# A recurrent recommender on one core: groups of rows begin a body sooner, and the matmul engine adds the last stage's biases

## What was changed

There are four parts. `Plan` lets the second group begin a body sooner, where its place allows, and the third group begin in the first group's last body, which so becomes two blocks wide (`WIDE_1`). Where both blocks are in the second recurrence (`plain`: SOFT_4 and REST), TensorE writes the biases into the banks ahead of the seeds, by a bf16 product of three bf16 parts of each bias with a constant; sigmoid then takes no bias operand, and `m_t` and the sum into `bank_n` become plain tensor_tensor instructions. SOFT_4 has the same mode in both blocks and is no longer cut in two per instruction. GpSimd copies the indices of two units of rows in one instruction. The copies of scores in two-block bodies take both steps' columns in one instruction per group.

```diff
+    def plain(self):
+
+
+        return self.modes == (AA, AA)
...
 ALONE = Phase((GG,), False, S, 0, S, 0, first=("x1",), second=("x2",))
 ALONE_FIRST = replace(ALONE, att_before=0, second=("x22",))
-ALONE_RESET = replace(ALONE, reset=((1, 0),))
-ALONE_LAST = replace(ALONE, first=("x3",))
-SOFT_1 = Phase((GG, GG), False, 2 * S, 0, S, 0, first=("x3",), reset=((0, 0),), soft=0)
+ALONE_RESET = replace(ALONE, reset=((1, 0),), second=("x22",))
+ALONE_BOTH = replace(ALONE, name="both")
+ALONE_LAST = replace(ALONE, second=("x2", "x3a"))
+WIDE_1 = Phase((GG, GG), False, 2 * S, 0, S, 0, first=("x3",), second=("x2",), turns=(3, 5))
+SOFT_1 = Phase((GG, GG), False, 2 * S, 0, 2 * S, 0, first=("x3",), reset=((0, 0),), soft=0)
 MIX_2 = Phase((AG, AG), True, 2 * S, 0, 2 * S, 0, first=("x3",), second=("x22",))
 MIX_2_LAST = replace(MIX_2, second=())
 SOFT_2 = Phase((AG, AG), True, 2 * S, 2, 2 * S, 0, first=("x3", "x4"), reset=((0, 1), (1, 0)), soft=1)
 MIX_3 = Phase((AG, AG), True, 2 * S, 2, 2 * S, 2, first=("x3",), second=("x4",))
-SOFT_3 = Phase((AG, AG), True, S, 2, 2 * S, 2, first=("x4",), reset=((1, 1),), soft=2)
+SOFT_3 = Phase((AG, AG), True, S, 2, 2 * S, 2, first=("x4",), reset=((1, 1),), soft=2, turns=(2, 4))
 MIX_4 = Phase((AG, AA), True, S, 2, S, 2, first=("x4",))
-SOFT_4 = Phase((AG, AA), True, 0, 2, S, 2, reset=((1, 0),), soft=3)
+SOFT_4 = Phase((AA, AA), True, 0, 2, S, 2, reset=((1, 0),), soft=3)
 REST = Phase((AA, AA), True, 0, 0, 0, 0)
...
-                n1 = larger(eng, "n1", (n[0] + (UN - 1)) >> 3, 8, 8, BODIES)
+                n1 = larger(eng, "n1", (n[0] + (UN - 1)) >> 3, 9, 9, BODIES)
                 n2, n3, n4 = [larger(eng, f"n{g + 1}", (n[g] + (UN - 1)) >> 3, 1, 1, BODIES) for g in range(1, NG)]
-                s2 = larger(eng, "s2a", n1 * 2 - n2 * 2, (n1 + 5) >> 1, 6, 2 * BODIES)
-                self.s2 = smaller(eng, "s2", s2, n1 - 2, 6, BODIES - 2)
-                self.before = larger(eng, "before", self.s2 - 1, 5, 5, BODIES - 3)
-                e2 = larger(eng, "e2", self.s2 + n2, n1 + 3, 11, 2 * BODIES)
-                e3 = larger(eng, "e3", n1 + n3, e2 + 2, 13, 2 * BODIES + 2)
-                e4 = larger(eng, "e4", e2 + 1 + n4, e3 + 2, 15, 3 * BODIES + 1)
+                s2 = larger(eng, "s2a", n1 * 2 - n2 * 2, (n1 + 4) >> 1, 6, 2 * BODIES)
+                self.s2 = smaller(eng, "s2", s2, n1 - 3, 6, BODIES - 3)
+                self.before = larger(eng, "before", self.s2 - 1, 5, 5, BODIES - 4)
+                e2 = larger(eng, "e2", self.s2 + n2, n1 + 3, 12, 2 * BODIES)
+                e3 = larger(eng, "e3", n1 - 1 + n3, e2 + 2, 14, 2 * BODIES + 2)
+                e4 = larger(eng, "e4", e2 + 1 + n4, e3 + 2, 16, 3 * BODIES + 1)
...
-            loop(ALONE, plan.s2, e[0] - 1)
-            one(ALONE_LAST, eng.snap(e[0] - 1), SOFT_1)
+            loop(ALONE_BOTH, plan.s2, e[0] - 2)
+            one(ALONE_LAST, eng.snap(e[0] - 2), WIDE_1)
+            one(WIDE_1, eng.snap(e[0] - 1), SOFT_1)
             one(SOFT_1, e[0], MIX_2)
...
+        def has_bias(phase, u):
+
+
+            return phase.plain and not (phase is SOFT_4 and u < 2)
...
-            groups_in = {ALONE: (0, 1), ALONE_FIRST: (0, 1), ALONE_RESET: (0, 1), ALONE_LAST: (0, 1),
+            groups_in = {ALONE: (0, 1), ALONE_FIRST: (0, 1), ALONE_RESET: (0, 1), ALONE_BOTH: (0, 1),
+                         ALONE_LAST: (0, 1), WIDE_1: (0, 1, 2),
...
+
+            def entry_of(uses, unit):
+
+                return unit * 4 if isinstance(unit, int) else held(pool, "entry", unit * 4, 0, TABLE - 4 * len(uses))
+
+            def stage(uses, g, at):
+
+                f, n = uses[0][0], len(uses)
+                for k, use in uses:
+                    if not (isinstance(use, int) and use == 1):
+                        pool.wait_ge(s_pair[k], (use - 1) * 64)
+                nc.gpsimd.tensor_copy(stage_idx[:, f:f + n, :].rearrange("p f k -> p (f k)"),
+                                      table[:, g, bass.ds(at, 4 * n)]).then_inc(s_stage[f], 1)
...
+                    if key == "x3" and phase is WIDE_1:
+                        own = larger(pool, "own", body - e[0], 1, 1, 2)
+                        out += [(((5, 1),), 2, own, "x3", 0), (((4, 2),), 2, 2, "x3", 1), (((5, 2),), 2, 3, "x3", 2)]
+                    elif key == "x3":
+                        n = since(pool, plan, phase, body, 0) + 2
                         unit = n * 2
                         if phase is SOFT_1:
-                            unit = larger(pool, "second", (body - e[0] + 1) * 2, 2, 2, 4)
-                        out += [(4 + k, 2, unit + k, n + 1, "x3", n) for k in (0, 1)]
+                            unit = larger(pool, "third", (body - e[0] + 2) * 2, 4, 4, 6)
+                        out += [(((4, n + 1), (5, n + 1)), 2, unit, "x3", n + 1)]
...
                         pool.wait_ge(s_turned[key], free)
+                    f, use = uses[0]
                     pool.wait_ge(s_stage[f], use)
-                    if k + 1 < len(seq):
-                        stage(*seq[k + 1][:4])
-                    else:
-                        stage(*ahead[:4])
-                    fetch(f)
+                    next_uses, next_g, unit = (seq[k + 1] if k + 1 < len(seq) else ahead)[:3]
+                    entry_at = entry_of(next_uses, unit)
+                    same = uses[0][0] == next_uses[0][0]
+                    for n in range(len(uses)):
+                        if n == len(uses) - 1 and not same:
+                            stage(next_uses, next_g, entry_at)
+                        fetch(uses[n][0])
+                    if same:
+                        stage(next_uses, next_g, entry_at)
...
+            def turn_own():
+
+                pe.wait_ge(s_filed["x3"], 2)
+                pe.wait_ge(s_pair[5], 64)
+                nc.tensor.transpose(turn_bank[:, 0:P], fetched[:, 5, :, :].rearrange("p k d -> p (k d)"),
+                                    ident[:, :]).then_inc(s_turned["x3"], 1)
...
+            def begin_with_bias(to, g, n):
+
+                k = {R_: 0, Z_: 1, N_: 2}[g]
+                mm(to[:, 0:n * 2 * P], bias_t[:, :], pick[:, k:k + n, :].rearrange("p k d -> p (k d)"), start=True,
+                   stop=True, skip_group_check=True)
+
             def seed(to, phase, g, x_of):
 
+                biased = phase.plain
+                if biased and g != N_:
+                    begin_with_bias(to, g, 1)
...
-                    mm(out_, gw[:, 6 * mode + g, :], x, start=n == 0, stop=True, skip_group_check=True)
+                    mm(out_, gw[:, 6 * mode + g, :], x, start=n == 0 and not biased, stop=True,
+                       skip_group_check=True)
...
+                pe.wait_ge(s_parts, 1)
+                nc.tensor.transpose(bank_1[:, P:2 * P], part_col[:, :, :].rearrange("p k d -> p (k d)"),
+                                    ident[:, :]).then_inc(s_partt, 1)
...
+                        if phase is WIDE_1 and u in (2, 4):
+                            pe.wait_ge(s_filed["x3"], 2 + u // 2)
...
                         seed(bank_z[1 - q], into, Z_, x_of)
+                        if into.plain:
+                            begin_with_bias(bank_n[1 - q], N_, 2)
...
+                    if u == 0 and phase is WIDE_1:
+                        turn_own()
+                    if u == phase.turns[0] and phase.first:
+                        if phase is WIDE_1:
+                            pe.wait_ge(s_filed["x3"], 4)
                         if phase in copied:
...
-            def gate(to, phase, src, lo, g, by_tanh):
+            def gate(to, phase, src, lo, g, by_tanh, biased):
 
 
                 for mode, at, width in phase.parts:
                     x = src[:, lo + at:lo + at + width]
-                    if by_tanh:
+                    if by_tanh and biased:
+                        last = A(to[:, at:at + width], x, ACT.Tanh, scale=0.5)
+                    elif by_tanh:
                         c = 4 * mode + g
                         last = A(to[:, at:at + width], x, ACT.Tanh, bias=half_col[:, c:c + 1], scale=0.5)
+                    elif biased:
+                        last = A(to[:, at:at + width], x, ACT.Sigmoid)
                     else:
                         last = A(to[:, at:at + width], x, ACT.Sigmoid, bias=bias(mode, g))
...
+                    if u in (0, 1) and phase is WIDE_1:
+                        act.wait_ge(s_turned["x3"], 2)
+                        file_one(2, 0, own, u).then_inc(s_filed["x3"], 1)
...
+            v.memset(pick[:, :, :], 0.0)
+            link(v.memset(part_col[:, :, :], 0.0))
+            for k in range(4):
+                last = v.memset(pick[k * E:k * E + 3, k, :], 1.0)
+            left = bias_col[:, 4 * AA:4 * AA + 4]
+            for part in range(3):
+                link(v.tensor_copy(part_b[:, :], left))
+                last = v.tensor_copy(part_col[:, :, part], part_b[:, :])
+                if part < 2:
+                    link(last)
```

(109 more changed lines are left out.)

84 lines of the change are left out of this document (46 added, 38 removed).

## What the kernel has to compute

```python
# B, T, E = 256, 200, 32; D = 64; lengths run from 1 to 200
x = emb[hist_item].reshape(B, T, D)

def gru(h, x_t, valid):                 # first recurrence, one step
    i_r, i_z, i_n = split(x_t @ wih.T + bih)
    h_r, h_z, h_n = split(h @ whh.T + bhh)
    r, z = sigmoid(i_r + h_r), sigmoid(i_z + h_z)
    n = tanh(i_n + r * h_n)
    return where(valid, (1 - z) * n + z * h, h)

# scores of every state by a small network of two layers, softmax over the T steps:
att = softmax(where(t < length, mlp([q, h_t, q - h_t, q * h_t]), -1e9))

def augru(h, h_t, a_t, valid):          # second recurrence, one step, own weights and biases
    ...                                 # r, n as above, z = a_t * sigmoid(i_z + h_z)
    return where(valid, (1 - z) * h + z * n, h)

# the last state, the target's and other embeddings go through a norm and three dense layers
```

## The kernel as it stood

| what | value |
|---|---|
| median of 3 runs | 1042.27 us |
| the profiled execution, its own time | 1040.67 us |
| its span in the profile | 1038.9 us |
| PE busy (TensorE) | 950.5 us, 91% |
| DVE busy (VectorE) | 745.3 us, 72% |
| ACT busy (ScalarE) | 539.6 us, 52% |
| POOL busy (GpSimd) | 545.2 us, 52% |
| `n_t` instructions, one per step | 416, which is 52 bodies of 8 |
| chain that ended last, by engine | PE 65%, DVE 17%, ACT 7%, issue 5%, POOL 2% |

### Its profile

The page is one execution under the profiler, slowest core; times in us unless marked ns, Lnnn a source line. Parts: engine busy times, 40 slices in busy tenths (PEclk is TensorE's granted clock), DMA queues, the critical chain, the costliest instruction groups (busy, mean ns, idle before and its releaser), DMA issues.

```text
span 1038.9 us, 24272 instructions
## 1 busy us (share of the span) xinstructions
PE 950.5 (91%) x6079; PEld 809.3 (78%) x6079; DVE 745.3 (72%) x2914; ACT 539.6 (52%) x1710; POOL 545.2 (52%) x684
## 2 busy tenths in 40 slices
PE   5799999999999999999999998999799787888786
PEld 3789889888888888888888887888688565666564
DVE  7267677676667767678888888888766666666665
ACT  8255555555555555565555546555545344444442
POOL 4777777777767777757777756774630000000000
PEclk9599999999999999999999999999999999999999
DMA  4511111111111111112111112121261100110110
GB/s 135 181 29 27 27 28 27 31 29 27 28 27 27 27 32 28 28 26 36 33 33 33 28 31 42 35 38 30 38 33 28 41 20 20 32 29 20 24 37 0
DMA packets 105631, 37.04 MB, mean 36 GB/s; under 512 B 93236, under 2 KB 102901, under 8 KB 105589
## 3 DMA queue, kind: packets, MB, share of 16 engines
q1 hardware_dynamic: 88308, 27.68, 10.4%
q0 software_dynamic: 17280, 8.88, 8.2%
HBM read 21.10 MB, written 0.73 MB: 21 GB/s over the span
## 4 chain that ended last, share of the span: by engine, by line
PE 65%; DVE 17%; ACT 7%; issue 5%; POOL 2%; DMA 1%; DVEq 0%; POOLq 0%; ACTq 0%
PE bank_r L658 24%; PE bank_n L658 6%; PE bank L678 6%; PE bank_r L652 5%; DVE m_t L1211 5%; PE bank_z L658 5%; ACT r_t L969 5%; PE bank L671 4%; PE bank_z L652 4%; PE bank L672 4%; DVE keep_t L1230 4%; DVE bank_n L1217 4%; DVE az_t L1226 3%; PE bank_n L652 3%; POOL fetched L500 2%
## 5 line engine op out<-in xcount | busy, mean ns | idle before, releaser
L500 POOL DMA_INDIRECT fetched<-emb,stage_idx x520 | 496.5, 955 | 152.0 <-issue 136.9
L969 ACT ACTIVATE r_t<-bank_r,bias_col 128x64 f32<-128x64 f32 (+1 forms) x422 | 141.4, 338 | 315.4 <-PE bank_r L658 311.2
L1211 DVE SCALAR_TENSOR_TENSOR m_t<-bank_n,bias_col,r_t 128x64 f32<-128x64 f32 (+1 forms) x432 | 134.5, 314 | 194.8 <-ACT r_t L969 170.6
L658 PE MATMUL bank_r<-keep_t,minus_r 128*128 128x64 f32 (+1 forms) x864 | 180.2, 294 | 54.1 <-DVE keep_t L1230 50.5
L658 PEld LDWEIGHTS bank_r<-keep_t,minus_r 128*128 128x128 f32 x864 | 131.6, 191 | 122.5 <-DVE keep_t L1230 113.0
L658 PE MATMUL bank_n<-state,gw 128*128 128x64 f32 (+1 forms) x864 | 185.1, 299 | 0.0
L969 ACT ACTIVATE z_t<-bank_z,bias_col 128x64 f32<-128x64 f32 (+1 forms) x422 | 141.4, 338 | 69.0 <-PE bank_z L658 61.1
L658 PE MATMUL bank_r<-v_t,gw 128*128 128x64 f32 (+1 forms) x864 | 174.3, 287 | 1.7 <-DVE v_t L1243 0.2
L658 PE MATMUL bank_z<-state,gw 128*128 128x64 f32 (+1 forms) x864 | 165.9, 277 | 0.0
L1217 DVE SCALAR_TENSOR_TENSOR bank_n<-m_t,bias_col,bank_n 128x64 f32<-128x64 f32 (+1 forms) x432 | 136.7, 320 | 14.9
L995 ACT ACTIVATE n_t<-bank_n 128x128 f32<-128x128 f32 (+1 forms) x416 | 104.8, 252 | 73.6 <-DVE bank_n L1217 69.4
(11 more groups left out here) (162 smaller groups left out, 1082.2 us busy)
## 6 DMA issues: line engine op xcount, KB each, us to landing
ring<-state SPq DMA_DIRECT2D x160, 64.0 KB
mult<-att_dram SPq DMA_DIRECT2D x72, 128.0 KB, 2.9
fetched<-emb,stage_idx POOLq DMA_INDIRECT x520, 2.4
ring<-sparse SPq DMA_DIRECT2D x16, 256.0 KB
gw<-gate_w SPq DMA_DIRECT2D x1, 768.0 KB, 5.3
aw<-att_w SPq DMA_DIRECT2D x2, 256.0 KB, 3.6
att_dram<-ring SPq DMA_DIRECT2D x4, 128.0 KB, 2.4
ring<-ints SPq DMA_DIRECT2D x1, 411.0 KB, 4.1
```

Of the source, the lines that this page charges most:

```text
L500: return nc.gpsimd.indirect_dma_start(out=dst, out_offset=None, in_=emb[:, :], in_offset=bass.IndirectOffsetOnAxis(ap=idx, axis=0))
L658: last = mm(to[:, lo:lo + width], w_of(mode), h[:, at:at + width], start=False, stop=True, skip_group_check=True)
L969: last = A(to[:, at:at + width], x, ACT.Sigmoid, bias=bias(mode, g))
L1211: last = v.scalar_tensor_tensor(m_t[:, at:at + width], bank_n[q][:, hn + at:hn + at + width], bias(mode, HN_), r_t[:, at:at + width], ALU. ...
```

## A guess before measuring

The prediction took the step's chain to bound the kernel. Its sum was 1042.3 - 17 (body exchange) + 3 (new waits) - 13 (biases) - 4 (SOFT_4) = about 1011 us, 8 in 10 between 1002 and 1022.

## Measured

Run time stayed within half a per cent, down by 0.24%.

The kernel takes 1039.3 us after the change (median of 17 runs, 1037.92 to 1042.09) against 1041.67 us before it (median of 17 runs of the same measurement), a ratio of 0.9976 with a 95% interval of 0.9967 to 0.9985. It is faster by 0.24%, and far from the 1011 us that were forecast.

What follows compares the result with a forecast made beforehand.

Steps and rivals of the forecast that it cites:

- the index copies: GpSimd's index copies, counted as nothing together with the longer set-up, because GpSimd isn't the limit.
- stalls of the fetches: Slower case: fetches around WIDE_1 stall over 21 us and REST gains nothing, about 1045 us; slower had chance 0.02.
- The removed body: One ALONE and one MIX body go, one WIDE_1 (20.5 us, estimate) comes; the exchange saves about 17 us.
- new waits: In the WIDE_1 body, whose extra unit must be fetched and turned within it: 3 us added.
- The biases: One sigmoid and two VectorE instructions shrink on the chain, about 0.22 us a step; 13 us over 47 pairs.
- the product for r: Bias product on TensorE, a quarter to a half of the 431 ns f32 seed, leaving about 0.06 us in odd steps.
- SOFT_4 unsplit: In SOFT_4, one instruction replaces two of 64 columns, saving 168 ns three times a step, 4 us.
- The longer set-up: Set-up of the changed kernel, longer than before, counted as nothing.

## Afterwards

### Why the prediction was wrong

**The main cause: the index copies were counted as nothing, because GpSimd "isn't the limit".** That step failed, and it is nearly the whole miss. The change gained what it was built for, and lost it again in the narrow bodies, where GpSimd's copy of the indices of two units starves the fetches. With one copy per unit again and all else of the change kept, the kernel took 1013.6 us against 1039.3; with the copy of two units alone put into the kernel before, it took 1063.66 us against 1041.89. The copy overwrites the indices of a fetch that was issued just before it, so it waits until that fetch has landed: 37.4 us in 21 copies between 60 and 440 us, where before the change GpSimd waited 16.6 us there for TensorE, that is, ran ahead. The prediction did name stalls of the fetches, but only around `WIDE_1` and as an unlikely case; the main loss came in the 24 narrow bodies ahead of it.

**The misreading behind it.** GpSimd was 52% busy before the change, some 74% in the narrow bodies (264.92 of the 360 us from 60 to 420 us), which looks like slack. But the gathers came every 1.25 us, of which 0.94 count as busy; twelve of them and three copies fill 15.6 of a narrow body's 16.3 us, and the only slack was the 0.69 us in which the copy waited for TensorE. GpSimd's round, from one copy to the same copy a body later, became 17.5 us, and cannot feed a body of 16.3 us. Moving the copy of two units behind the last fetch took the landing wait away and gave a round of 16.66 us and 1029.76 us: the smaller excess brings the smaller loss.

**How 1 us a body became 25 us.** It took no more than 24 narrow bodies: eleven rounds of GpSimd took 17.3 us each and the eleven bodies fed by them 17.4, where 16.3 was a body's length before. On TensorE the loss shows in two forms. It waited for rows for 11.6 us between 60 and 440 us, and its clock fell: after one stall (busy 1.20 of 3 us) the granted clock was 0.52 and 0.51 for the next 14 us though TensorE was then busy all the time, and two bodies took 20.8 and 17.9 us instead of 16.3 each. With one copy per unit the clock was 1.00 from 60 to 420 us. The Trainium skill, "TensorE: Matmul & The Clock Gate", section "What's actually happening", describes this as a gate that goes to 1.2 GHz after idleness and back after activity; the trace agrees, with 0.51 to 0.52 of 2.4 GHz behind the stall and 1.00 from 136 us on. By the rows the lower clock is a symptom and no second loss: a slower TensorE delays the fetches only if GpSimd waits for it, and GpSimd did so for 0.9 us in all between 60 and 440 us. This is worked out; no run kept the clock up with the late fetches.

**The removed body was right in kind and too large in size.** Of 52 bodies of 8 steps one mixed two-block body (MIX_2, 21 us) went and a narrow one became two blocks wide, as predicted, and I gave the exchange 14 us net of new waits. With the copies out of the way it brought about 10: seven MIX_2 bodies at 144.3 us became six at 123.2, but body 24, the one that became two blocks wide, went from 16.7 to 24.8 us (20.5 and 3 us of waits were assumed), the softmax body behind it (SOFT_1) from 22.1 to 24.3, and the narrow one ahead of it from 16.4 to 17.3. The sign of the new waits was seen, their size not.

**The biases: the right price, the wrong path.** The sigmoid lost 90 ns (89 were read) and `m_t` 59 (66 were read), but I put one sigmoid and both VectorE instructions on the step's chain and got 0.22 us a step. The step got 0.096 us shorter, 7.8 us over the first ten bodies of REST, the last stage. It runs through z: the fourth product of the step, the sigmoid of z, `az_t`, `keep_t`, the next keep product. With a bias column given back to the sigmoid of z alone the REST body went from 19.02 to 19.75 us and the kernel to 1047.6 us; given back to r alone, 19.02 us and 1040.79 us. Before the change the two paths met within a few hundredths of a microsecond: `z_t` (901.18 to 901.55 us) and the sum into `bank_n` (901.44, for 0.35 us) let `az_t` start at 901.70. So the step could gain no more than the shorter of the two gains. Whether the sigmoid of z would have gained as much without the shorter VectorE instructions was not tried. The Trainium skill, "ScalarE: Activation LUTs", section "What ACT_TABLE_LOAD costs", gives about 93 ns for an operand read through a pointer; the rows agree with 367 against 277 ns.

**TensorE hides the bias products.** I put the product for r at a quarter to a half of a 431 ns seed, and expected it to eat most of the gain in every second step, where TensorE's products idled 0.17 us ahead of the keep product. It is longer than that, 0.28 us, but the seed behind it starts 0.12 us after it does (904.64 and 904.76 us), and both steps of a pair became equally shorter. The 0.17 us was not all the slack either: ahead of the same keep product the weight load waited 0.57 us for `keep_t` before the change, and still waits 0.54 us after it, while in the other step TensorE's products idle 0.37 us.

**SOFT_4 unsplit**, one instruction for both blocks instead of two in the last softmax body, was put at 4 us; the body went from 27.4 to 21.3 us, 6.1, with shorter gates in it as well. **The longer set-up** was rightly counted as nothing: the first `state` (a step's last instruction on VectorE) comes 3.4 us later, but the second body starts at 59.4 us after the change and at 59.8 before.

**The range.** Without the copies of two units the change gained 28 us (1041.89 to 1013.6), against 31 forecast, and part of this nearness is luck. The forecast terms brought some 24: about 10 for the body, 8 for the biases, 6 for SOFT_4. Another 3.5 us, which the sum did not have, came in the mixed bodies from SOFT_2 to MIX_4 (159.8 to 156.3), 2.2 of it in SOFT_3, where the change turns the rows a step later and TensorE's wait of 2.3 us for them is gone. The range of 1002 to 1022 us priced errors in the terms and none in the part that was dismissed in one clause.

### What to carry to other kernels

Judge an engine that feeds others by its round, from one instruction to the same one a body later, and by what it waits for, not by its busy share: an engine whose only wait is for its consumer has just that wait as slack, and once it waits for its consumer no more, its round is the pace of both. Merging small instructions on it is no gain if the merged one must wait for the younger of two uses; overwrite the older one, or give it a second buffer. Before an instruction on a step's chain is made shorter, look for a second path that ends at the same join, since only the later of the two counts.

### What the runs showed of the hardware that was not expected

- Gathers on GpSimd come 1.25 us apart (0.94 busy and 0.30 of issue). A copy of indices issued ahead, between two fetches, costs almost nothing (203.97 for 0.20 us, the next gather at 204.33, 1.30 us after the one before); with the copy behind the last fetch, so that the next fetch needs it at once, GpSimd idles 0.83 to 0.93 us ahead of that fetch.
- A stall in which TensorE was busy 1.20 of 3 us was followed by 14 us at a granted clock of 0.51 to 0.52 with TensorE busy throughout; the body in which it fell took 4.5 us longer than 16.3 and the next 1.6.
- `m_t` with its bias read from a column, as scalar_tensor_tensor, takes 351 ns, and without, as tensor_tensor, 292; `keep_t`, a scalar_tensor_tensor with a constant, takes 292.
